# Attention: row maxima joined in one operation and split out of PSUM; the last group's sums in another bank, its end in halves

**Profile.** How to read it: one execution, slowest core, us unless ns; L and a number is a source line. 1 busy time by engine, 2 the same in 40 slices (tenths; PEclk the granted TensorE clock), 3 DMA queues, 4 the chain that set the end, 5 groups by cost and what they waited for, 6 DMA issues and landing times. The chain is left out here.

```text
span 959.3 us, 10466 instructions; the slowest of 8 cores (936.6 to 959.3 us)
## 1 busy us (share of the span) xinstructions
PE 812.3 (85%) x3420; PEld 449.5 (47%) x3420; DVE 722.1 (75%) x914; ACT 478.0 (50%) x774; POOL 599.7 (63%) x461
## 2 busy tenths in 40 slices
PE   3389889899889766977989869979798898989998
PEld 2343334334332222423444328867576786655455
DVE  6379989999799979997999981774655552667674
ACT  4554775665564553664777743433334221334352
POOL 3048778999889867887999973333333480255163
PEclk9758767979765555956999989989999998989799
DMA  7431734345163461330702009723432359336001
GB/s 222 103 84 44 176 85 91 100 121 141 45 142 111 84 169 44 84 82 22 164 23 67 34 11 280 203 67 108 123 110 66 110 168 241 75 77 165 2 2 44
DMA packets 69782, 98.10 MB, mean 102 GB/s; under 512 B 7008, under 2 KB 29792, under 8 KB 69728
## 3 DMA queue, kind: packets, MB, share of 16 engines
q1 hardware_dynamic: 69728, 97.44, 38.2%
HBM read 68.51 MB, written 25.17 MB: 98 GB/s over the span
## 5 line engine op out<-in xcount | busy, mean ns | idle before, releaser
L479 POOL TENSOR_TENSOR s_hc<-s_h,s_C_in 128x512 f32<-128x512 f32 x256 | 328.1, 1305 | 94.3 <-DVE s_h L808 82.5
L671 ACT ACTIVATE s_dt_ps<-s_dt_ps,s_negA 128x512 f32<-128x512 f32 x256 | 167.7, 660 | 135.4 <-PE s_dt_ps L967 133.9
L983 PE MATMUL s_dtx_ps<-s_both_in,s_spread 64*128 64x512 f32 x256 | 142.9, 591 | 58.3 <-DVE s_dtxB L791 40.4
L791 DVE TENSOR_TENSOR s_dtxB<-s_dtx_ps,s_B_in 128x512 f32<-128x512 f32 x224 | 150.4, 671 | 33.4 <-PE s_dtx_ps L983 30.2
L967 PE MATMUL s_dt_ps<-s_both_in,s_spread 64*128 64x512 f32 x256 | 158.3, 618 | 20.4 <-DVE s_h L808 20.3
L808 DVE TENSOR_TENSOR_SCAN s_h<-s_dt_ps,s_carry,s_dtxB 128x512 f32<-128x512 f32 x128 | 161.0, 1270 | 9.7 <-issue 9.7
L808 DVE TENSOR_TENSOR_SCAN s_h<-s_dt_ps,s_dtxB 128x512 f32<-128x512 f32 x128 | 155.3, 1213 | 5.5 <-DVE s_dtxB L791 5.3
L983 PEld LDWEIGHTS s_dtx_ps<-s_both_in,s_spread 64*128 64x128 f32 x256 | 53.9, 228 | 153.5 <-DVE s_dtxB L791 92.1
L1362 POOL TENSOR_TENSOR s_w_tail<-s_raw,s_w_head 128x1536 fp32r<-128x1536 f32 x14 | 51.1, 3649 | 100.6 <-ACT s_w_head L1258 100.6
L991 PE MATMUL s_y_ps<-s_hc,s_gather 128*32 128x512 f32 x512 | 95.5, 829 | 2.9 <-POOL s_hc L479 2.9
L967 PEld LDWEIGHTS s_dt_ps<-s_both_in,s_spread 64*128 64x128 f32 x256 | 57.6, 225 | 80.1 <-DVE s_h L808 70.9
(11 more groups left out here) (340 smaller groups left out, 1543.4 us busy)
## 6 DMA issues: line engine op xcount, KB each, us to landing
s_C_in<-C_s SPq DMA_DIRECT2D x32, 256.0 KB, 7.9
both_s<-s_parts SPq DMA_DIRECT2D x28, 256.0 KB, 3.0
s_both_in<-both_s SPq DMA_DIRECT2D x28, 256.0 KB, 6.5
s_k_stack<-k_s SPq DMA_DIRECT2D x12, 512.0 KB, 8.3
k_s<-s_kq_out SPq DMA_DIRECT2D x8, 512.0 KB, 3.2
s_raw<-gate_w SPq DMA_DIRECT2D x14, 256.0 KB, 4.1
s_raw<-up_w SPq DMA_DIRECT2D x14, 256.0 KB, 4.7
s_raw<-down_w SPq DMA_DIRECT2D x14, 256.0 KB, 5.0
```

The source lines that it names most:

```text
L479: nc.gpsimd.tensor_tensor(hc[:, w % 8], h[:, w % 8], C_in[:, it % 2, v % 4], ALU.mult).then_inc(multiplied, 1)
L671: nc.scalar.activation(decay(w), decay(w), ACT.Exp, scale=negA[:, i:i + 1]).then_inc(exp_done, 1)
L791: nc.vector.tensor_tensor(dtxB[:, w % BRING], dtx_ps[:, POSITION[w] % 2], B_in[:, it % 2], ALU.mult).then_inc(b_done, 1)
L983: nc.tensor.matmul(dtx_ps[:, n % 2], spread[64:P, q], both_in[64:P, u, r, :], start=True, stop=True).then_inc(dtx_ready, 1)
```

**Timings so far.**

| | us |
|---|---|
| three timed runs | 966.8, 965.32, 956.72 (median 965.32) |
| the profiled execution | 961.06 |
| its span on the slowest core | 959.3 (the eight cores: 936.6 to 959.3) |
| busy: TensorE matmul | 812.3 (85%) |
| busy: VectorE | 722.1 (75%) |
| busy: GpSimd | 599.7 (63%) |
| busy: ScalarE | 478.0 (50%) |
| mean granted TensorE clock, cores | 0.834 to 0.859 |

**Task.**

```python
def _L0_ffn_ref(x, Wa, Wp, w_std, w_rec):        # x: (4, 1024, 512), normalised
    fused = x @ (Wa * col_scale[None, :])
    ...                                          # Q, K of 24 + 8 channels a head, V of 32
    scores = jnp.einsum('bhtd,bhsd->bhts', Qf, Kf) * scale
    scores = jnp.where(causal[None, None], scores, jnp.finfo(scores.dtype).min)
    attn = jax.nn.softmax(scores, axis=-1)
    out = jnp.einsum('bhts,bhsd->bhtd', attn, V)
    y = out.transpose(0, 2, 1, 3).reshape(Bx, Tx, C)
    return y @ Wp
```

**Modification.** A row's maxima stand as two parts side by side in `mx`, and one `reduce_max` over the pair writes the joined maxima into `nm`; an unused second part is filled once with a very low number. The negation and the split into head and tail move behind the turn, and read it from PSUM. The sums of step 0's tile now run as one more step of `total`. In the last group alone the sums go to the other bank, ahead of the products of the last step, and reciprocal, multiplication, head and tail run in two halves of the queries, so that the output rows of each half wait for their own half.

```diff
@@ -27,6 +27,7 @@
 
 OWN = SEQ // PER_BATCH
 HIDE = -1e30
+LOWEST = -3e38
 
 HIDDEN = 8
 
@@ -1648,10 +1649,10 @@
     for hh in range(4):
         for i in range(SLOTS):
             if PAIR * (i + 1) > 512:
-                SCORES.append((hh, i, 0, 512, i + 2))
-                SCORES.append((hh, i, 512, PAIR * (i + 1) - 512, i))
+                SCORES.append((hh, i, 0, 512, 1))
+                SCORES.append((hh, i, 512, PAIR * (i + 1) - 512, 0))
             else:
-                SCORES.append((hh, i, 0, PAIR * (i + 1), i))
+                SCORES.append((hh, i, 0, PAIR * (i + 1), 0))
     NSCORE = len(SCORES)
 
     COUNTS = [8, 7, 6, 3, 0, 0]
@@ -1726,9 +1727,9 @@
         later_k = sb("later_k", [P, P])
         mask_q = sb("mask_q", [P, 2, P], BF16)
         mask_k = sb("mask_k", [P, 2, P], BF16)
-        mx = sb("mx", [P, 4, 6])
-        nm = sb("nm", [P, 8, 4, SLOTS], F32R)
-        nm_t = sb("nm_t", [8 * SLOTS, P], F32R)
+        mx = sb("mx", [P, 4, SLOTS, 2])
+        nm = sb("nm", [P, 8, 4 * SLOTS])
+        nm_t = sb("nm_t", [4 * SLOTS, 2, P], F32R)
         rec = sb("rec", [P, OWN])
         o_ps = ps("o_ps", [P, 4, 512])
         e_ps = ps("e_ps", [P, 4, 512])
@@ -1774,6 +1775,14 @@
                 return e_ps[:, n % FIRST_RING - 2, :]
             return s_ps[:, n % FIRST_RING if it == 0 else n % 2, :]
 
+        def sum_bank(it):
+
+            return it % 2 if it < ITS - 1 else 1 - it % 2
+
+        def columns(it, h):
+
+            return slice(0, OWN) if it < ITS - 1 else slice(OWN // 2 * h, OWN // 2 * (h + 1))
+
         def row_bank(i):
 
             return s_ps[:, (USES * ITS + i) % 2, :] if i < 2 else e_ps[:, i, :]
@@ -1813,7 +1822,7 @@
                     for a in range(2):
                         queries = q_st[it][QK + a:QK + a + 1].bitcast(F32)
                         sp.dma_start(queries.rearrange("a h (k t) -> a (h k) t", t=P),
-                                     nm_t[4 * SLOTS * a:4 * SLOTS * (a + 1), :].bitcast(F32)).then_inc(maxima_loaded, 16)
+                                     nm_t[:, a, :].bitcast(F32)).then_inc(maxima_loaded, 16)
 
                 sp.dma_start(rows_v("x1_s")[1], xb).then_inc(early_moved, 16)
                 sp.dma_start(wp[:, :, :], d["wp"].rearrange("(c p) m -> p c m", p=P)).then_inc(early_moved, 16)
@@ -1933,9 +1942,10 @@
                         act.wait_ge(y_split, 3 * (it - 2) + TAIL)
                     nc.scalar.activation(yn[:, it % 2], y_ps[:, it % 2], ACT.Copy).then_inc(y_out, 1)
 
-                def head(it):
-                    act.wait_ge(y_split, 3 * it + NORMED)
-                    nc.scalar.activation(y_head[:, it, :], yn[:, it % 2], ACT.Copy).then_inc(y_split, 1)
+                def head(it, h):
+                    cols = columns(it, h)
+                    act.wait_ge(y_split, 3 * (it + h) + NORMED)
+                    nc.scalar.activation(y_head[:, it, cols], yn[:, it % 2, cols], ACT.Copy).then_inc(y_split, 1)
 
                 for it in range(ITS):
                     for k in range(NSTEP):
@@ -1956,9 +1966,10 @@
                         if it and k == 1:
                             bring_out(it - 1)
                         if it and k == NSTEP - 1:
-                            head(it - 1)
+                            head(it - 1, 0)
                 bring_out(ITS - 1)
-                head(ITS - 1)
+                for h in range(2):
+                    head(ITS - 1, h)
 
             @block.vector
             def _(dve):
@@ -1979,7 +1990,8 @@
                                                    ALU.subtract, ALU.mult)
                 last.then_inc(normed, 1)
                 dve.sem_inc(ring_free, 2)
-                nc.vector.memset(nm[:, 2:8, :, :].bitcast(F32), 0.0)
+                nc.vector.memset(nm[:, 1:8, :], 0.0)
+                nc.vector.memset(mx[:, :, 0:2, 1], LOWEST)
 
                 def late(n, i):
 
@@ -2011,39 +2023,42 @@
                                             ALU.subtract).then_inc(o_free[n % 4], 1)
 
                 def maximum(it, s, n):
-                    hh, _, _, keys, slot = SCORES[s]
+                    hh, slot, _, keys, part = SCORES[s]
                     dve.wait_ge(ring_ready, n + 1)
-                    nc.vector.reduce_max(mx[:, hh, slot:slot + 1], score_bank(it, n)[:, 0:keys], axis=AX_X).then_inc(ring_free, 1)
-
-                def negate(it):
+                    nc.vector.reduce_max(mx[:, hh, slot, part:part + 1], score_bank(it, n)[:, 0:keys], axis=AX_X).then_inc(ring_free, 1)
+
+                def join_maxima(it):
 
                     dve.wait_ge(ring_free, USES * it + NSCORE + 2)
-                    late = mx[:, :, 2:4]
-                    nc.vector.tensor_tensor(late, late, mx[:, :, 4:6], ALU.max).then_inc(negated, 1)
-                    dve.wait_ge(negated, 3 * it + 1)
-                    nc.vector.tensor_scalar(nm[:, 0], mx[:, :, 0:SLOTS], -1.0, None, ALU.mult).then_inc(negated, 1)
-                    dve.wait_ge(negated, 3 * it + 2)
-                    nc.vector.scalar_tensor_tensor(nm[:, 1], mx[:, :, 0:SLOTS], -1.0, nm[:, 0].bitcast(F32),
-                                                   ALU.mult, ALU.subtract).then_inc(negated, 1)
-
-                def copy_maxima(it, n):
+                    nc.vector.reduce_max(nm[:, 0, :], mx[:, :, :, :].rearrange("p h s a -> p (h s) a"), axis=AX_X).then_inc(negated, 1)
+
+                def split_maxima(it, n):
                     dve.wait_ge(ring_ready, n + 1)
                     if it:
                         dve.wait_ge(maxima_loaded, 32 * it)
-                    nc.vector.tensor_copy(nm_t[:, :], s_ps[0:8 * SLOTS, n % 2, 0:P]).then_inc(ring_free, 1)
-
-                def normalise(it):
+                    turned = s_ps[0:4 * SLOTS, n % 2, 0:P]
+                    nc.vector.tensor_scalar(nm_t[:, 0, :], turned, -1.0, None, ALU.mult).then_inc(negated, 1)
+                    dve.wait_ge(negated, 2 * it + 2)
+                    nc.vector.scalar_tensor_tensor(nm_t[:, 1, :], turned, -1.0, nm_t[:, 0, :].bitcast(F32),
+                                                   ALU.mult, ALU.subtract).then_inc(ring_free, 1)
+
+                def invert(it, h):
                     dve.wait_ge(sum_ready, it + 1)
-                    if it:
+                    if it and h == 0:
                         dve.wait_ge(y_split, 3 * (it - 1) + TAIL)
-                    nc.vector.reciprocal(rec[:, :], y_ps[:, it % 2, :]).then_inc(rec_done, 1)
-                    dve.wait_ge(rec_done, it + 1)
+                    cols = columns(it, h)
+                    nc.vector.reciprocal(rec[:, cols], y_ps[:, sum_bank(it), cols]).then_inc(rec_done, 1)
+
+                def normalise(it, h):
+                    cols = columns(it, h)
+                    dve.wait_ge(rec_done, it + h + 1)
                     dve.wait_ge(y_out, it + 1)
-                    nc.vector.tensor_tensor(yn[:, it % 2], yn[:, it % 2], rec[:, :], ALU.mult).then_inc(y_split, 1)
-
-                def tail(it):
-                    dve.wait_ge(y_split, 3 * it + HEAD)
-                    nc.vector.tensor_tensor(y_tail[:, it, :], yn[:, it % 2], y_head[:, it, :].bitcast(F32),
+                    nc.vector.tensor_tensor(yn[:, it % 2, cols], yn[:, it % 2, cols], rec[:, cols], ALU.mult).then_inc(y_split, 1)
+
+                def tail(it, h):
+                    cols = columns(it, h)
+                    dve.wait_ge(y_split, 3 * (it + h) + HEAD)
+                    nc.vector.tensor_tensor(y_tail[:, it, cols], yn[:, it % 2, cols], y_head[:, it, cols].bitcast(F32),
                                             ALU.subtract).then_inc(y_split, 1)
 
                 def pick_rows(i):
@@ -2057,8 +2072,8 @@
 
                 for s in range(NSCORE):
                     maximum(0, s, s)
-                negate(0)
-                copy_maxima(0, NSCORE)
+                join_maxima(0)
+                split_maxima(0, NSCORE)
                 dve.wait_ge(w_split, 1)
                 nc.vector.tensor_tensor(o_tail[:, :, :], wp[:, :, :], o_head[:, :, :].bitcast(F32), ALU.subtract).then_inc(w_split, 1)
                 for it in range(ITS):
@@ -2067,20 +2082,25 @@
                         if it + 1 < ITS:
                             for s in scores_of(k):
                                 if s == 0:
-                                    dve.wait_ge(negated, 3 * (it + 1))
+                                    dve.wait_ge(negated, 2 * it + 1)
                                 maximum(it + 1, s, n + s)
                             if k == MAXIMA_STEP:
-                                copy_maxima(it + 1, n + NSCORE)
+                                split_maxima(it + 1, n + NSCORE)
                             if k == MAXIMA_STEP - 1:
-                                negate(it + 1)
+                                join_maxima(it + 1)
                         if it and k == MAXIMA_STEP:
-                            normalise(it - 1)
+                            invert(it - 1, 0)
```

(45 more changed lines are left out.)

**After the run.** Faster: a run takes 0.82% less time than it did.

| | before | after |
|---|---|---|
| median of 20 runs each, us | 958.67 (954.22 to 969.43) | 951.97 (948.56 to 974.5) |
| ratio, 95% interval | | 0.9918 (0.9901 to 0.9935) |
| profiled execution, us | 961.06 | 950.07 |
| its span, slowest core, us | 959.3 | 948.4 |

The change made the kernel 0.8% faster. The medians and ranges are of all 20 executions; the ratio leaves out those in which the cores of a die ran at a lower granted clock (four of the changed kernel's), so it isn't quite 951.97 / 958.67. The three runs that were known ahead had a median of 965.32 us; 20 runs of the same kernel have 958.67.

A forecast was written before the change was run, and what follows sets the result against it. TensorE's waits for VectorE between head groups were taken as the bound: 2.9 + 1.9 - 0.3 + 0.8 + 0.3 + 0.7 = 6.3 us, so 965.3 - 6.3 = 959.0 us, range 952.5 to 965.0.

The forecast's parts named there:

- The main cause: Ahead of the next group's turn: VectorE's 128x8 tensor_tensor between SBUF tiles, 5.31 us, is kept out while GpSimd adds.
- the split of the maxima into head and tail: At the hand-overs: its two operations read PSUM and at most one SBUF tile, so the wait should go.
- The stall of the first hand-over: TensorE's turn at the first hand-over waits for VectorE's tensor_tensor; removing that stall gains 2.9 us.
- The half clock behind it: After the first hand-over TensorE ran 5 us at granted clock 0.50; full speed there gains another 1.9 us.
- the turn at its end: Second hand-over: the turn waited only 0.71 us, and one short operation more moves behind it; gain 0.4 us.
- the third stretch: Only its closing turn at the third hand-over was counted: it waited 0.69 us; gain 0.4 us.
- The end: Last group: sums no longer wait 0.81 us for a copy, last rows' inputs come in halves; gain 0.7 us.
- The longer wait for the maxima's transfer: Behind the turn at the hand-overs: the split makes the maxima's transfer later, taking back 0.3 us.
- The turn ahead of the first group: The very first turn has two short VectorE operations fewer ahead of it; gain 0.3 us.
- the level: Starting time of the kernel before, 965.3 us, from which the 6.3 us were taken; three earlier runs lay 10 us apart.

**Why the prediction was partly right.**

I forecast 6.3 us off a kernel of 965.3 us, 959.0 us, with a range of 952.5 to 965.0. The kernel went from 958.67 to 951.97 us in 20 runs each, a ratio of 0.9918 (0.9901 to 0.9935), and 951.97 lies just under the range. Below, a turn is TensorE's transposition of a group's row maxima at the hand-over between two of the four groups; the first stretch runs from the turn ahead of the first group to the one at the first hand-over, and so on; the last from the third hand-over to the end.

**The main cause, as I put it, is right.** VectorE's small join of the maxima took two sources from SBUF while GpSimd added up probabilities, and it was held until GpSimd's run ended: 5.3 us for a 128x8 operation, with TensorE waiting 2.87 us for it at the first hand-over between groups. With the join alone turned back into a tensor_tensor, in the changed kernel, the ratio was 1.0011 (0.9984 to 1.0038). With that same tensor_tensor and GpSimd's additions cut to 32 columns it took 0.176 us. The Trainium skill, "SBUF — State Buffer", section "Who interferes with whom", states that VectorE contends with GpSimd over a shared pair of ports when it has two SBUF inputs and GpSimd reads SBUF, or runs in a two-port mode, and not otherwise. The traces agree: tensor_tensor 5.30 us, reduction 0.19 us in the midst of the additions, split out of PSUM 0.28 us for each of its operations.

**That the split of the maxima into head and tail must leave SBUF is right**, and more needed than I said. With the reduction alone put into the kernel before, the wait moved into the negation, a tensor_scalar with a single source in SBUF, which took 5.08 us; the ratio was 0.9973 (0.994 to 1.0005). No trace here names the mode in which it ran.

**The stall of the first hand-over, which I put at 2.9 us, is right**: the stretch that ends with it went from 27.75 to 24.98 us in the mean of eight cores.

**The half clock behind it, which I put at 1.9 us, is right and shown to be caused by the stall.** With the tensor_tensor put back at the first hand-over alone, the stretch behind it, whose instructions were untouched, went from 27.3 us at a granted clock of 1.00 to 29.4 us at 0.89, 2.1 us more. Together with 0.4 us for the turn at its end, which no longer waits, I had 2.3 us for this stretch; it measured 2.6.

**The step that failed in the mechanism is the third stretch.** I put 0.4 us on it, for a turn that no longer waits 0.7 us, and no half clock. It became 2.3 us shorter in the mean (34.03 to 31.70 us), at a granted clock of 0.79 to 0.89 instead of 0.80. The wait at the turn where it begins has no part in it: brought back alone it left the ratio at 0.9929 (0.9903 to 0.9955). It is the first stall again: brought back alone, one hand-over and 29 us earlier, it set the third stretch to 33.7 to 33.9 us at 0.80 on seven of eight cores, and the ratio to 1.0004 (0.9979 to 1.0029). Over all kernels profiled, 30 cores with that stall and 30 without, the third stretch took 33.7 and 31.8 us in the mean. In all that one stall of 2.5 us cost 6.3 us of the 8.1 by which the stretches became shorter. I took the rows of half clock only from the 5 us behind the stall and didn't read the granted clock of the stretch after: in the kernel before it was 0.50 to 0.56 from 893 to 907.5 us, in the changed one 0.50 for 5.2 us and back at 1.00 within 4.2 more. How the effect passes from one stretch to the next wasn't settled. In both kernels the clock falls there after TensorE has waited for VectorE, up to 1.8 and 1.7 us at a time, and what differs is how long it stays down.

**The end, which I put at 0.7 us, is right.** With the last group's sums and halves turned back the last stretch took 38.6 us for 37.9. **The longer wait for the maxima's transfer was mis-sized.** I took 0.3 us for it once. It grew by 0.3 us at the second hand-over and at the third, so that of the 0.7 us of the end only 0.4 show between the last turn and the end, and from nothing to 0.67 us at the first, where the half clock had hidden it. **The turn ahead of the first group, 0.3 us, is right**: TensorE's wait there went from 2.1 to 1.70 us on every core.

**The step that put the time outside the range is the level.** I took 965.3 us from three runs that lay 10 us apart (956.7 to 966.8); 20 runs gave 958.67. From that level my 6.3 us lead to 952.4, already under the range, and the measured ratio to 950.8. The two errors went the same way, 6.6 us from the level and, by the ratio (7.9 us for 6.3), about 1.6 from the third stretch. The range was also too narrow for its own runs: the lowest of the three less my 6.3 us is 950.4, and I had set its lower end at 952.5.

**What to carry to other kernels.**

Where a tiny operation of VectorE shows microseconds in the trace, look at what GpSimd is doing: if both end together, take the operation off that path. Here a reduction over one source did it (0.19 us), and reading PSUM (0.28 us). Look at its neighbours too, or the wait only moves one instruction on, as it did into the negation (5.08 us). Price a stall of TensorE by the granted clock of the whole stretches that follow, not by its own length: 2.5 us of waiting cost 6.3 here, while a VectorE held for 3.1 us, which TensorE reached late, cost 0.3. And where the runs known lie 1% apart, the forecast of a time is no better than that, whatever the sum says.

**What the runs showed of the hardware that I had not expected.**

VectorE did not get in between GpSimd's additions at the hand-overs. In the changed kernel with the join put back to two sources, the join, issued at 845.06, waited for the end of the addition under way and of all that followed, 5.3 us at 1.0 us an addition. The Trainium skill, "SBUF — State Buffer", section "Who interferes with whom", has the first to issue hold the shared ports for its whole instruction while the other blocks; here the block lasted over several, and the measurement decides. In the last group it was otherwise. There, in the changed kernel, VectorE's multiplication of two SBUF tiles took 1.00 us where it takes 0.69 undisturbed, in the middle of GpSimd's run:

```profile
926.43 7.22 POOL L1914 TENSOR_TENSOR s_row_sum<-s_row_sum,s_prob 128x384 f32<-128x384 f32 x7
...
927.95 1.00 DVE L2056 TENSOR_TENSOR s_yn<-s_yn,s_rec 128x512 f32<-128x512 f32 x1
```

The addition beside it, from 928.37, took 1.45 us where the others of this run take 1.0. What decides between the two cases was not tried. And the cost of one stall reached over a second hand-over, to the third stretch, which no row of the stall itself shows.
